# X2 loaded in halves on two queues, waits reordered, GpSimd's scaling behind XN, second distances three groups later

## What was changed

X2's first half is issued by SyncE and its second by ScalarE, each with a semaphore; K moves from ScalarE's queue to SyncE's, behind X2's half, and LW goes ahead of X. At eleven places that wait for several semaphores, the one that is expected last is listed first. GpSimd's scaling of VW and UW waits for XN. The distances of image 1 are taken at group 6 and no longer at group 3. The wait in `link` for the statistics moves ahead of the one for `eps_set`.

```diff
@@ sync
-            sp.dma_start(X2[:], x_fm2).then_inc(ld_x, 16)
+            sp.dma_start(X2[:, 0, :], x_fm2[:, 0, :]).then_inc(ld_x, 16)
+            sp.dma_start(K[:], consts).then_inc(ld_k, 16)
             sp.dma_start(CW[:], conv_w).then_inc(ld_cw, 16)
@@ gpsimd
+            pool.wait_ge(gn_var, 1)
             pool.wait_ge(zeroed, 7)
-            pool.wait_ge(gn_var, 1)
             nc.gpsimd.tensor_tensor(grs[:, :, 0], gvar[:, :, 0], half_neg[:, 0:2], ALU.pow).then_inc(gn_rs, 1)
+            pool.wait_ge(xn_done, 2)
             pool.wait_ge(ld_lw, 16)
@@ tensor
+            pe.wait_ge(gn_sent, 2)
             pe.wait_ge(ld_k, 16)
-            pe.wait_ge(gn_sent, 2)
...
-            pe.wait_ge(ld_cw, 16)
-
             def offsets(j):
 
                 pe.wait_ge(xn_done, j + 1)
+                if j == 0:
+                    pe.wait_ge(ld_cw, 16)
@@ keys_queries
+                pe.wait_ge(yf_done, b + 1)
                 pe.wait_ge(ld_aw, 16)
-                pe.wait_ge(yf_done, b + 1)
@@ turn_probs
+                if m == 0 and u >= NU - 2:
+                    pe.wait_ge(e_first, u - (NU - 2) + 1)
+                else:
+                    pe.wait_ge(e_norm, normalised_on_pool(i + 1))
                 if m >= 1 and u == 0:
                     pe.wait_ge(q_done, queries_ready(m))
                 elif m == 0 and i >= 5:
                     pe.wait_ge(e_inv, i - 1)
                 elif i >= 1:
                     pe.wait_ge(et_sb, i)
-                if m == 0 and u >= NU - 2:
-                    pe.wait_ge(e_first, u - (NU - 2) + 1)
-                else:
-                    pe.wait_ge(e_norm, normalised_on_pool(i + 1))
@@ scalar
-            act.dma_start(K[:], consts).then_inc(ld_k, 16)
+            act.dma_start(X2[:, 1, :], x_fm2[:, 1, :]).then_inc(ld_xb, 16)
+            act.dma_start(LW[:], lstm_w).then_inc(ld_lw, 16)
             act.dma_start(X[:], x_fm).then_inc(ld_x1, 16)
-            act.dma_start(LW[:], lstm_w).then_inc(ld_lw, 16)
...
+            act.wait_ge(om_mm, 1)
             act.wait_ge(ld_cw, 16)
-            act.wait_ge(om_mm, 1)
...
             def tokens_out(b):
+                act.wait_ge(ln0_st, b + 1)
                 act.wait_ge(t0_mm, b + 1)
-                act.wait_ge(ln0_st, b + 1)
@@ vector
-            dve.wait_ge(ld_x, 16)
             for j in range(2):
+                dve.wait_ge((ld_x, ld_xb)[j], 16)
                 ins = nc.vector.bn_stats(gstat[:, j, 0:6], X2[:, j, :])
+            link(ins)
             dve.wait_ge(eps_set, 6)
-            link(ins)
...
+            dve.wait_ge(gn_rs, 1)
             dve.wait_ge(zeroed, 7)
-            dve.wait_ge(gn_rs, 1)
...
-            dve.wait_ge(ld_k, 16)
-
             def offsets_out():
 
+                dve.wait_ge(om_mm, 2)
                 dve.wait_ge(ld_cw, 16)
-                dve.wait_ge(om_mm, 2)
...
             def positions(j):
 
                 dve.wait_ge(omt_done, j + 1)
+                if j == 0:
+                    dve.wait_ge(ld_k, 16)
@@ groups
-                if g == SOONER:
-                    distances(1, slice(0, TAPS))
-                elif g == SOONER + 1:
+                if g == SOONER + 1:
                     offsets_out()
                 elif g == 2 * SOONER:
+                    distances(1, slice(0, TAPS))
                     positions(1)
@@ scale
+                dve.wait_ge(t_rs, 3 * m + j + 1)
                 dve.wait_ge(centred, 2 * m + j + 1)
-                dve.wait_ge(t_rs, 3 * m + j + 1)
+                if j == 1:
+                    dve.wait_ge(yb_done, 2 * m + 2)
...
                     if o == SCALED[1]:
-                        dve.wait_ge(yb_done, 2 * m + 2)
                         scale(m, 1, T1[:, m, :], R2[:], TB[:, m, :]).then_inc(t1_done, 1)
```

More of the change, by code:

```diff
@@ L223, in hybrid_kernel @@
             "ld_x", "ld_x1", "ld_cw", "ld_dw", "ld_aw", "ld_lw", "ld_k", "ld_v", "zeroed", "fb_zero", "cs_zero"))
-        eps_set = sem("eps_set")
+        eps_set, ld_xb = sem("eps_set"), sem("ld_xb")
         v_link = sem("v_link")
```

## The computation

```python
x = x + _L0_conv_ref(_gn(x), offset_w, offset_b, dcn_weight)   # group norm with 32 groups
# in _L0_conv_ref: om = conv3x3(x, offset_w) + offset_b
#   offset = om[..., :18], mask = sigmoid(om[..., 18:])
#   value = bilinear samples of x at 9 taps, moved by offset, times mask
#   result = einsum('nhwc,cf->nhwf', value, w)
t = _to_tokens(x)
t = t + _L1_attn_ref(_ln_t(t), ...)        # 8 heads of 32, layer norms, gelu(y w1) * (y wv)
t = t + _L1_ffn_ref(_ln_t(t), ...)
def step(carry, xs):                       # 256 steps in sequence
    h, c = carry
    xi_t, xf_t, xg_t, xo_t = xs
    i_t = jax.nn.sigmoid(xi_t + h @ V_i)
    f_t = jax.nn.sigmoid(xf_t + h @ V_f)
    g_t = jnp.tanh(xg_t + h @ V_c)
    o_t = jax.nn.sigmoid(xo_t + h @ V_o)
    c_new = h * c + i_t * g_t
    h_new = o_t * jnp.tanh(c_new)
    return ((h_new, c_new), h_new)
```

## Where the time went without the edit

| | before |
|---|---|
| time, median of 3 | 381.32 us |
| profiled execution, its own time | 380.76 us |
| its span | 378.9 us |
| PE busy | 350.2 us (92%) |
| DVE busy | 239.1 us (63%) |
| ACT busy | 225.1 us (59%) |
| POOL busy | 56.8 us (15%) |
| K, issued at 0.72 us on ACT's queue | lands 3.3 us later |
| GpSimd's scaling of VW and UW | starts at 7.51 us, last piece starts at 9.33 us |
| a step of the recurrence: ACT's tanh of the cell (L979) | starts at 202.02 us, lasts 0.15 us |
| the same step: DVE's H (L1354) | starts at 202.20 us |

### Its profile

The page is one execution under the profiler, slowest core; times in us unless marked ns, Lnnn a source line. Parts: engine busy times, 40 slices in busy tenths (PEclk is TensorE's granted clock), DMA queues, the critical chain, the costliest instruction groups (busy, mean ns, idle before and its releaser), DMA issues.

```text
span 378.9 us, 15328 instructions
## 1 busy us (share of the span) xinstructions
PE 350.2 (92%) x5881; PEld 192.3 (51%) x5934; DVE 239.1 (63%) x1230; ACT 225.1 (59%) x1072; POOL 56.8 (15%) x124
## 2 busy tenths in 40 slices
PE   7999999899999999999999989999999999988886
PEld 3566675544554555455545544554455445543332
DVE  3678755556666666675766576756766666664443
ACT  2767664527754865586458646864685477543442
POOL 5001112212201221121112111211121112010000
PEclk9999999999999999999999999999999999999999
DMA  7000000000000000000000000000000000000000
GB/s 233 2 1 13 9 16 19 9 1 4 2 3 4 6 3 3 2 8 2 3 6 3 5 2 6 3 3 3 7 3 4 3 5 5 2 2 6 2 3 6
DMA packets 4807, 3.98 MB, mean 10 GB/s; under 512 B 3837, under 2 KB 4286, under 8 KB 4734
## 3 DMA queue, kind: packets, MB, share of 16 engines
q1 hardware_dynamic: 4432, 2.45, 2.4%
q10 hardware_dynamic: 302, 0.55, 0.4%
HBM read 2.20 MB, written 0.26 MB: 7 GB/s over the span
## 4 chain that ended last, share of the span: by engine, by line
PE 65%; DVE 15%; ACT 12%; issue 7%; DMA 1%; POOL 0%; DVEq 0%; POOLq 0%
PE bank L790 18%; PE bank L399 9%; PE bank L570 8%; DVE bank L1344 6%; PE bank L586 5%; DVE H L1354 5%; PE bank L485 5%; ACT bank L979 4%; ACT bank L972 4%; PE bank L473 4%; PE bank L607 4%; ACT E L895 2%; PE bank L687 2%; PE bank L721 1%; PE bank L699 1%
## 5 line engine op out<-in xcount | busy, mean ns | idle before, releaser
L399 PE MATMUL bank<-FB 128*128 128x512 bf16 (+3 forms) x433 | 125.7, 361 | 9.0 <-issue 7.8
L790 PEld LDWEIGHTS bank<-H,VW 64*32 64x32 f32 x3060 | 52.1, 106 | 105.0 <-DVE H L1354 103.1
L972 ACT ACTIVATE bank<-bank 64x8 f32<-64x8 f32 x256 | 37.6, 147 | 87.7 <-PE bank L790 84.8
L790 PE MATMUL bank<-H,VW 64*32 64x4 f32 x3060 | 74.3, 176 | 12.1 <-DVE H L1354 1.7
L1344 DVE TENSOR_TENSOR_SCAN bank<-bank,SU 64x12 f32<-64x12 f32 x256 | 48.5, 190 | 49.9 <-ACT bank L972 46.8
L1354 DVE SCALAR_TENSOR_TENSOR H<-TO,bank 64x4 f32<-64x4 f32 x256 | 40.8, 159 | 44.8 <-ACT bank L979 34.1
L376 POOL TENSOR_SCALAR E<-E,rinv 128x256 f32<-128x256 f32 x62 | 29.8, 482 | 125.8 <-DVE rinv L1142 125.8
L399 PEld LDWEIGHTS bank<-FB 128*128 128x128 bf16 x486 | 37.9, 98 | 20.9 <-issue 2.8
L979 ACT ACTIVATE bank<-bank 64x4 f32<-64x4 f32 x256 | 38.4, 150 | 16.1 <-DVE bank L1344 0.3
L976 ACT ACTIVATE TO<-bank 64x4 f32<-64x4 f32 x256 | 43.8, 171 | 6.1
L1338 DVE SCALAR_TENSOR_TENSOR SU<-H,bank 64x4 f32<-64x4 f32 x256 | 41.3, 161 | 9.1
(11 more groups left out here) (122 smaller groups left out, 307.4 us busy)
## 6 DMA issues: line engine op xcount, KB each, us to landing
AW<-in_attn_w SPq DMA_DIRECT2D x1, 768.5 KB, 7.1
DW<-in_dcn_w SPq DMA_DIRECT2D x1, 288.0 KB, 5.3
X<-in_x_fm SPq DMA_DIRECT2D x1, 256.0 KB, 3.1
X<-in_x_fm ACTq DMA_DIRECT2D x1, 256.0 KB, 5.0
T<-T0T SPq DMA_DIRECT2D x16, 16.0 KB, 1.8
Y<-YT SPq DMA_DIRECT2D x16, 16.0 KB, 1.8
out_dram<-OUT SPq DMA_DIRECT2D x8, 32.0 KB, 1.4
K<-in_consts ACTq DMA_DIRECT2D x1, 181.0 KB, 3.3
```

Of the source, the lines that this page charges most:

```text
L399: nc.tensor.matmul(idle[:, 0:n], FB[:, 0:P], FB[:, 0:n], start=True, stop=True)
L790: mm = nc.tensor.matmul(gate_out(m, gate, r, slice(B * s, B * (s + 1))), VW[0:C, gate, r], H[0:C, (STEPS * m + s - 1) % RING, :], start=Fa ...
L972: nc.scalar.activation(GT[:, :, 1:3].rearrange("p b g -> p g b"), b_cell[m % 2][0:C, 0:2 * P].rearrange("p (g s b) -> p g s b", g=2, b=B)[ ...
```

## Measured

The edit hardly moved the run time (-0.34%).

The kernel with the change took 380.26 us (median), the kernel before 381.32 us beside it. The ratio is 0.9966 with a 95% interval of 0.9956 to 0.9976, so the change saves 381.32 x 0.0034 = 1.3 us (0.9 to 1.7). On a second chip the ratio was 0.9963 (0.9951 to 0.9976). One of the seven runs on either side, at 392.20 and 396.14 us, and the profiled execution of experiment 2, at 392.77 us, fell in a slow state with a lower granted clock: no ratio counts such runs, and of that profile only rows at a granted clock of 1.00 are read.

A forecast was written before the change was run, and what follows sets the result against it. The prediction took one chain in the first 25 us, from X2's landing to the recurrence, as the bound. Load 0.20, waits 0.18, scaling 0.08 and distances 0.67 sum to 1.13 us: 381.32 - 1.13 = 380.2 us, range 379.5 to 381.1.

The forecast's parts named there:

- the load: At the start, X2 in halves on two queues with K behind lands perhaps 0.5 us sooner; 0.20 us counted.
- the reordered waits: On the early chain, listing the last wait first saves 0.06 us at each of three places: 0.18 us.
- the moved distances: Image 1's distances, 0.75 us of VectorE at 16.25 us, fit in its 1.13 us hole three groups later: 0.67 us.
- ScalarE's hats for image 1: In the loss case, they start late behind the moved distances and return the 0.67 us at group 9.
- three places: Waits on gn_var, gn_rs and xn_done, on the chain outside the filler's reach, counted at 0.06 us each.
- The step that failed: Beyond the three counted places, waits long satisfied were said to change nothing when reordered.
- full from 22.4 us on: TensorE has nothing between its groups from then on, so what the first 25 us save should reach the end.
- the cap of 0.26 us: The average stands at 5.61 us behind TensorE's filler, which ends at 5.35 us; at most 0.26 us comes through.
- GpSimd's scaling: It starts beside XN and shares its 0.97 us; behind it, the first XN may be 0.08 us shorter.
- the strongest way to a loss: K lands after 5.6 us and holds the average, late hats return 0.67 us: 381.5 us; slower had chance 0.05.

The follow-up runs named there:

- experiment 2: The kernel before with image 1's distances moved from group 3 to group 6 as the only edit: 380.17 us beside 380.87 us, ratio 0.998.

## Review

### Why the prediction was right, and which of its terms missed

The forecast was 380.2 us, a gain of 1.13 us; 380.26 us was measured, and a gain of 1.3 us by the ratio (0.9 to 1.7). The direction and the sum hold, and the largest term was right in mechanism and in size. That the sum came so close is partly luck: the load, counted at 0.20 us, gave nothing that can be told from none, and the reordered waits gave 0.19 us more by the traces than was counted for them.

The main cause of the gain is the moved distances. By the times alone they can't be ranked against the waits, since the intervals of the two overlap; the traces rank them, 0.66 to 0.68 us against 0.37.

- **The moved distances, counted at 0.67 us: right, and the main cause of the gain.** VectorE took 0.75 us for image 1's distances in front of A products that TensorE waited for, and idled 1.13 us three groups later. With the rest of the change in place and only the distances back at their old group, the kernel took 380.42 us, 0.9982 of the kernel before (interval 0.9973 to 0.9992), against 0.9966 with them moved; moved alone they gave 0.998 (0.997 to 0.999). The turned offsets of the second pair started at 19.64 us with the distances in the old place and at 18.98 us in the new one, and the first H of the recurrence at 83.21 and 82.55 us: 0.66 us. VectorE's idle time there fell from 1.13 to 0.47 us. The forecast had feared that ScalarE's hats for image 1, now later, would give the 0.67 us back. They didn't: from the turned offsets to the first H it took 63.71 us with the distances moved alone and 63.72 us before.
- **The order of the waits, counted at 0.18 us: the mechanism was right, the size about half.** With the waits reordered alone the ratio was 0.9984 (0.9975 to 0.9994), and the traces show 0.37 us: 0.23 us between the averages and the offsets, where the forecast counted 0.06 for each of three places (it was 0.06, 0.07 and 0.10), and 0.14 us after the turned offsets. The step that failed is the one that took every later place for one where the wait had long been satisfied. The forecast held TensorE to be full from 22.4 us on, but in the kernel before the chain leaves TensorE at 59.4 us for VectorE, and behind that two later places meet a wait that is still open: `turn_probs` of tile 0, and `scale` of tile 0, where VectorE's idle time fell from 0.43 to 0.33 us. The Trainium skill's page "Perfetto Trace Analysis", section "Identifying Dependency Chains", tells of EventSemaphore instructions put in front of an instruction with several waits; the traces agree, and show that the wait listed first is the one that isn't put there.
- **The load, counted at 0.20 us: nothing that can be told from none.** The forecast saw that TensorE's filler stands in front of the average; what failed is the cap of 0.26 us, which took the filler's end at 5.35 us as given. That was one execution. With the load alone the statistics started at 3.22 us for 3.87, yet the average at 5.73 for 5.61, and the time was 0.9994 of before (0.9983 to 1.0004). With the whole change but the distances, and with the waits alone and the old load, the average started at 5.84 us in both.
- **GpSimd's scaling, counted at 0.08 us: right in direction, its size not settled.** The first XN took 0.57 us with the scaling beside it in the profile before and 0.46 and 0.45 us in two others with it beside; behind XN it left 0.42 us. That is 0.03 to 0.15 us. But XN also took 0.42 us with the waits reordered alone, when GpSimd had to wait for LW until 7.99 us. So what the new place saves depends on when LW lands, and the scaling's wait alone wasn't tried.
- **K, which the forecast named as the strongest way to a loss, did no harm.** Second on its queue, it landed about 1.16 + 3.4 = 4.6 us, before the average in all runs, and not after 5.6 us. The load's price was CW, the weights of the offsets, which the forecast passed over. Issued 0.5 us later, it landed at 5.0 to 7.8 us with the new order (five profiles, 3.4 to 6.1 us after its issue) and at 4.8 to 5.1 us with the old one (three, 3.6 to 3.9 us after). In a second profile of the same change the average came at 5.03 us and XN's first half was ready at 7.25, and the offsets then stood until 7.91 us for CW. CW ahead of K wasn't tried.

The two profiled spans, 378.9 and 378.5 us, show only 0.4 us of the gain. Counted from the copy of the averages the first H comes 1.22 us sooner, by 0.39 us up to the offsets, 0.68 up to the turned offsets of the second pair and 0.15 behind them; 0.30 us of it is hidden since the average came later, behind a filler that took 4.87 us for 4.18. From the first to the last H the profile after is 0.14% slower (293.27 us for 292.86). Neither part of the change does that alone: with all of it but the distances the steps took 292.84 us, and with the distances moved alone the last 183 of them took 209.70 us for 209.73 before. Two more profiles with the whole change before the steps, both on a chip where the kernel before took 381.73 us and not 380.87, had 293.36 and 293.72 us. Whether the chip or the single execution sets this pace, or the two parts together do, stays open; the ratio of runs side by side is 0.9966 and 0.9963 on either occasion.

### What to carry to other kernels

List the wait that is expected last first, but count it only where that wait really ends the idle time on the chain; each such place gave 0.06 to 0.10 us here. A block of work in front of a product that another engine waits for is best moved into the next hole of its own engine, and what that gives is read from two rows, its length and the hole's (0.75 and 1.13 us gave 0.66). Before loading something sooner, look at everything that the next product needs: here the filler took the gain, and behind it stood CW, which landed later with the new order in four of five profiles (6.0 to 7.8 us, for 4.8 to 5.1 with the old order).

### What the runs showed of the hardware

TensorE's filler starts at 1.17 us in every profile, with nothing but itself before it, and its first products come every 0.43 us, the lower of the two clock levels (1.2 GHz); at the higher one (2.4 GHz) the 5 products behind the average took 1.24 us. The moment of the rise differed between executions of the same program: 11 products took 4.87 us in one profile of the change and 3.92 us in another, and the profile gives the granted clock as 1.00 in both. That moved the average by 0.8 us (5.84 and 5.03), more than any edit of the load did.

A transfer of half the size didn't land in half the time: X2 whole took 3.1 to 3.5 us to landing, each half, the two issued together, 2.5 to 3.0. The Trainium skill's page "DMA: Bandwidth & Descriptors", section "Anatomy of one DMA — SWDGE (gpsimd) path", gives a fixed part of about 2 us for one transfer, on GpSimd's path; on the queue of SyncE 16 KB landed in 1.8 us in all, a little under it.
